# First sweep of a graph and attention layer: ScalarE's order of work, the softmax sum, the broadcast of the receivers, and the roots of the variances

### What is the reference?

```python
xn = _layernorm(x, axis=-1)                                   # x: 50000 x 256
# messages of 12500 edges, sorted by receiver (dst)
cut = 0.5 * (jnp.cos(edge_weight * jnp.pi / CUTOFF) + 1.0)
W = (edge_feats @ W_dist + b_dist) * cut[:, None]
msgs = embed_table[node_z][senders] * W
agg = jax.ops.segment_sum(msgs, receivers, num_segments=50000)
gnn = jnp.concatenate([xn, agg], axis=1) @ W_comb + b_comb
# linear attention over all nodes: one softmax over the 50000 keys of each feature
xr = rmsnorm(xn, g_pre)
q, k, v = jnp.split(xr @ w_qkv, 3, axis=-1)
k = jax.nn.softmax(k, axis=-1)                                # with 4 memory keys ahead
context = jnp.einsum('bhdn,bhen->bhde', k, v)
x = x + gnn + rmsnorm(out @ w_out + b_out, g_out) + xn
# then a feed-forward on the rows that score highest
```

### Which lines change?

- The normalization on ScalarE moves behind the copy of the merged messages and the exponentials.
- `xr` gets a column of ones, and the product that forms `acc` has 257 columns instead of 256; the last one is the softmax sum. The exponential no longer sums, and the small update of `denom` is gone.
- The row of receivers in PSUM, which had been a product of ones with a diagonal that VectorE built in each step (two passes in f32), is now two bf16 products of a broadcast column with the identity, for the upper and lower byte of the receiver.
- The two roots for a pair of blocks are formed without the two reciprocals; the chain is spread between the row statistics at the step's start, and the scale and bias of the normalization come from there.
- The target row of a merged message is formed in three small instructions instead of four, and the copy of the edge ends is made once for four tiles, at the end of the step.

```diff
 
-        xr = la(4, J, C)
+        xr = la(4, J, C + 4)
         xs_a = la(4, 2, 2, BLOCK, dt=BF16)
...
         bn = la(8, 6)
-        pair = la(2, 12, 8)
+        pair = la(2, 7, 8)
...
         newton_a = la(2, 2, 8)
+        root_a = la(2, 8)
...
         decay = la(4)
-        row_sum = la(4)
-        denom = la(1)
-        acc = la(C)
+        acc = la(C + 4)
...
+        dst_hl = la(2, NT, dt=BF16)
...
-        diag = la(2, P)
...
                     k = t.ring(4)
-                    wait(pool, ends_ready, t.n + 1)
+                    wait(pool, ends_ready, t.of(1, 4) + 1)
 
                     wait(pool, emb_in[k], t.of(16, 4))
-                    wait(pool, lead_step, (t - 3).of(4, 1))
+                    wait(pool, lead_step, (t - 3).of(3, 1))
...
-                b = s + 1
-                if b.within(NB):
-
-                    n, k4, h = rows_of(b), b.ring(4), b.ring(2) * J
-                    pr = pair[:, k4 // 2]
-                    wait(act, scale_step, b.of(4, 2) + 4)
-                    wait(act, x_in[k4], b.of(16, 4) + 16)
-                    wait(act, sums_ready, (b - 3).n)
-                    for j in range(J):
-                        ins = sc.activation(xr[0:n, k4, j], x_r[0:n, k4, j], ACT.Identity, scale=pr[0:n, 7, h + j:h + j + 1], bias=pr[0:n, 9, h + j:h + j + 1])
-                    ins.then_inc(normed, 1)
...
                     wait(act, keys_ready, b.n + 1)
                     wait(act, max_step, 3 * b.n + 3)
                     wait(act, et_ready, (b - 1).n)
-                    sc.activation(e_t[:, b.ring(2), 0:w], psum[2][:, 0:w], ACT.Exp, bias=neg_max[:, k:k + 1], accum_out=row_sum[:, k:k + 1])
+                    sc.activation(e_t[:, b.ring(2), 0:w], psum[2][:, 0:w], ACT.Exp, bias=neg_max[:, k:k + 1])
 
                     sc.activation(decay[:, k:k + 1], run_max[:, (k - 1) % 4:(k - 1) % 4 + 1], ACT.Exp, bias=neg_max[:, k:k + 1]).then_inc(exp_ready, 1)
+                b = s + 1
+                if b.within(NB):
+
+                    n, k4, h = rows_of(b), b.ring(4), b.ring(2) * J
+                    pr = k4 // 2
+                    wait(act, scale_step, b.of(2, 2) + 1)
+                    wait(act, x_in[k4], b.of(16, 4) + 16)
+                    wait(act, sums_ready, (b - 3).n)
+                    for j in range(J):
+                        ins = sc.activation(xr[0:n, k4, j, 0:C], x_r[0:n, k4, j], ACT.Identity, scale=pow_out[0:n, pr, 1, h + j:h + j + 1], bias=pair[0:n, pr, 5, h + j:h + j + 1])
+                    ins.then_inc(normed, 1)
                 t = s - 1
                 if t.within(NT):
                     wait(act, contrib_ps, t.n + 1)
@@ -889,7 +889,7 @@
...
-            v.memset(denom, 0.0)
+            v.memset(xr, 1.0)
...
+            v.tensor_copy(ident_b[:], ident[:])
+            chain(v.tensor_scalar(ei[:, 0], ends[:, 0], 0xFF00, None, ALU.bitwise_and))
+            chain(v.tensor_scalar(ei[:, 1], ends[:, 0], 0xFF, None, ALU.bitwise_and))
+            v.tensor_copy(dst_hl[:, 0], ei[:, 0])
+            chain(v.tensor_copy(dst_hl[:, 1], ei[:, 1]))
...
             def step_a(s):
+                p = s + 1
+                root = p.ring(2) == 0 and p.within(NB)
+                kr, turns, built = p.ring(4) // 2, p.of(3, 2), p.of(2, 2)
                 b = s - 3
                 if b.within(NB):
 
@@ -947,93 +955,88 @@
                     wait(dve, exp_ready, b.n + 1)
                     wait(dve, sums_ready, b.n + 1)
                     wait(dve, acc_step, b.n)
-                    v.scalar_tensor_tensor(denom, denom, decay[:, kb:kb + 1], row_sum[:, kb:kb + 1], ALU.mult, ALU.add)
-                    v.scalar_tensor_tensor(acc, acc, decay[:, kb:kb + 1], psum[4][:, 0:C], ALU.mult, ALU.add).then_inc(acc_step, 1)
-                b = s + 3
-                if b.within(NB):
-                    n = rows_of(b)
-                    wait(dve, x_in[b.ring(4)], b.of(16, 4) + 16)
-                    for j in range(J):
-                        ins = v.bn_stats(bn[0:n, 4 * b.ring(2) + j], x_r[0:n, b.ring(4), j])
-                    if b.ring(2) == 1:
-                        ins.then_inc(stats_step, 1)
-                p = s + 1
-                root = p.ring(2) == 0 and p.within(NB)
-                kr, turns = p.ring(4) // 2, p.of(3, 2)
+                    v.scalar_tensor_tensor(acc[:, 0:C + 1], acc[:, 0:C + 1], decay[:, kb:kb + 1], psum[4][:, 0:C + 1], ALU.mult, ALU.add).then_inc(acc_step, 1)
                 if root:
                     wait(dve, seed_ready, p.of(1, 2) + 1)
                     v.scalar_tensor_tensor(newton_a[:, kr], pow_in[:, kr], -0.5, seed_a[:, kr], ALU.mult, ALU.mult).then_inc(newton_step, 1)
+                x = s + 3
+                if x.within(NB):
+                    wait(dve, x_in[x.ring(4)], x.of(16, 4) + 16)
+                    stat_rows(x, 0)
+                if root:
+                    wait(dve, newton_step, turns + 1)
+                    v.tensor_tensor(newton_a[:, kr], newton_a[:, kr], seed_a[:, kr], ALU.mult).then_inc(newton_step, 1)
+                if x.within(NB):
+                    stat_rows(x, 1)
+                if root:
+                    wait(dve, newton_step, turns + 2)
+                    wait(dve, normed, (p - 2).n)
+                    v.scalar_tensor_tensor(pow_out[:, kr], newton_a[:, kr], 1.5, seed_a[:, kr], ALU.add, ALU.mult).then_inc(newton_step, 1)
+                if x.within(NB):
+                    stat_rows(x, 2)
+                if root:
+                    wait(dve, newton_step, turns + 3)
+                    v.scalar_tensor_tensor(pair[:, kr, 5], pair[:, kr, 0], -0.5, pow_out[:, kr, 1], ALU.mult, ALU.mult).then_inc(scale_step, 1)
+                    v.tensor_tensor(root_a[:, kr], pow_in[:, kr, 1], pow_out[:, kr, 1], ALU.mult).then_inc(scale_step, 1)
+                if x.within(NB):
+                    ins = stat_rows(x, 3)
+                    if x.ring(2) == 1:
+                        ins.then_inc(stats_step, 1)
+                if root:
+                    wait(dve, scale_step, built + 2)
+                    v.tensor_tensor(rms[:, bass.ds(p.n * J, 2 * J)], root_a[:, kr], pow_out[:, kr, 0], ALU.mult)
 
                 q = s + 2
                 stats = q.ring(2) == 0 and q.within(NB)
-                kq, at, done = q.ring(4) // 2, q.of(5, 2), q.of(4, 2)
+                kq, at = q.ring(4) // 2, q.of(5, 2)
                 pq = pair[:, kq]
                 b = s - 1
                 if b.within(NB):
                     w, kb = rows_of(b) * J, b.ring(4)
                     wait(dve, keys_ready, b.n + 1)
                     v.tensor_reduce(blk_max[:, kb:kb + 1], psum[2][:, 0:w], AX.X, ALU.max).then_inc(max_step, 1)
-                if root:
-                    wait(dve, newton_step, turns + 1)
-                    v.tensor_tensor(newton_a[:, kr], newton_a[:, kr], seed_a[:, kr], ALU.mult).then_inc(newton_step, 1)
                 if stats:
 
                     wait(dve, stats_step, at + 1)
-                    v.tensor_tensor(pq[:, 0], bn[:, :, 1], bn[:, :, 4], ALU.add)
-                    v.tensor_tensor(pq[:, 1], bn[:, :, 1], bn[:, :, 4], ALU.subtract)
-                    v.tensor_tensor(pq[:, 2], bn[:, :, 2], bn[:, :, 5], ALU.add).then_inc(stats_step, 1)
+                    v.tensor_tensor(pq[:, 0:2].rearrange("p f e -> p e f"), bn[:, :, 1:3], bn[:, :, 4:6], ALU.add)
+                    v.tensor_tensor(pq[:, 2], bn[:, :, 1], bn[:, :, 4], ALU.subtract).then_inc(stats_step, 1)
                 t = s + 1
                 if t.within(NT):
 
-                    k = t.ring(2)
                     wait(dve, attr_tr, (t - 1).n)
-                    wait(dve, dst_row, (t - 1).n)
-                    v.tensor_copy(attr_c[:, k, 0:RBF], attr[:, bass.ds(t.n, 1), :])
-                    v.tensor_scalar(diag[:, k], ident[:], dst_f[:, bass.ds(t.n, 1)], None, ALU.mult).then_inc(edge_cols, 1)
-                if root:
-                    wait(dve, newton_step, turns + 2)
-                    v.scalar_tensor_tensor(pow_out[:, kr], newton_a[:, kr], 1.5, seed_a[:, kr], ALU.add, ALU.mult).then_inc(newton_step, 1)
+                    v.tensor_copy(attr_c[:, t.ring(2), 0:RBF], attr[:, bass.ds(t.n, 1), :]).then_inc(edge_cols, 1)
                 if stats:
                     wait(dve, stats_step, at + 2)
-                    v.scalar_tensor_tensor(pq[:, 3], pq[:, 1], 0.25, pq[:, 1], ALU.mult, ALU.mult).then_inc(stats_step, 1)
+                    v.scalar_tensor_tensor(pq[:, 3], pq[:, 2], 0.25, pq[:, 2], ALU.mult, ALU.mult).then_inc(stats_step, 1)
                 if (s - 1).within(NB):
                     wait(dve, max_step, 3 * (s - 1).n + 1)
                     p_ = (kb - 1) % 4
                     v.tensor_tensor(run_max[:, kb:kb + 1], blk_max[:, kb:kb + 1], run_max[:, p_:p_ + 1], ALU.max).then_inc(max_step, 1)
                 if stats:
                     wait(dve, stats_step, at + 3)
```

(133 more changed lines are left out.)

### What did one profiled run look like?

How to read it: one execution, slowest core, us unless ns; L and a number is a source line. 1 busy time by engine, 2 the same in 40 slices (tenths; PEclk the granted TensorE clock), 3 DMA queues, 4 the chain that set the end, 5 groups by cost and what they waited for, 6 DMA issues and landing times.

```text
span 3113.9 us, 72086 instructions
## 1 busy us (share of the span) xinstructions
PE 2533.6 (81%) x17324; PEld 1857.5 (60%) x17324; DVE 2459.6 (79%) x8413; ACT 1552.3 (50%) x4183; POOL 1828.8 (59%) x1496
## 2 busy tenths in 40 slices
PE   5599999999977777777777722659999999999998
PEld 1366666666656666666666612436666666666666
DVE  7588888888859999999999977646666766766764
ACT  0477677777727777777777740023322322332331
POOL 1366666666567777777777810046565566665563
PEclk7699999999989999999999955579999999999999
DMA  8866656655568989999899840023233232232231
GB/s 262 100 170 171 173 169 169 170 169 169 155 163 217 225 224 220 226 227 219 223 225 224 211 86 0 0 48 78 73 76 76 71 78 76 70 79 75 71 80 46
DMA packets 336447, 433.27 MB, mean 139 GB/s; under 512 B 179629, under 2 KB 257774, under 8 KB 336254
## 3 DMA queue, kind: packets, MB, share of 16 engines
q1 hardware_dynamic: 204382, 290.33, 30.2%
q0 software_dynamic: 106624, 128.86, 22.4%
q10 hardware_dynamic: 25376, 13.31, 2.3%
HBM read 251.42 MB, written 155.23 MB: 131 GB/s over the span
## 4 chain that ended last, share of the span: by engine, by line
PE 41%; DVE 30%; issue 16%; DVEq 4%; DMA 4%; ACT 4%; POOL 0%; ACTq 0%; SPq 0%; POOLq 0%
PE bank L1424 40%; DVE area L1147 4%; DVE area L1166 4%; DVE area L1206 3%; ACT area L755 2%; DVE area L1127 2%; DVE area L1115 2%; DVE area L1137 2%; DVE area L957 2%; DVEq L454 2%; DMA area<-area 2%; DMA slot_tab<-area 1%; DVEq L453 1%; PE bank L1466 1%; DVE area L1269 1%
## 5 line engine op out<-in xcount | busy, mean ns | idle before, releaser
L641 POOL DMA_INDIRECT area<-agg_tab,area x392 | 613.7, 1566 | 116.9 <-issue 104.9
L841 ACT ACTIVATE area<-bank,b_c 128x512 f32<-128x512 f32 x392 | 269.5, 687 | 721.4 <-PE bank L1424 721.4
L1424 PE MATMUL bank<-area,w_s 128*128 128x512 bf16 x2352 | 520.4, 381 | 40.0 <-DMA area<-area 37.5
L1424 PE MATMUL bank<-w_s,area 128*128 128x256 bf16 x4704 | 521.4, 273 | 0.0
L1424 PEld LDWEIGHTS bank<-w_s,area 128*128 128x128 bf16 x4704 | 460.3, 98 | 63.5
L672 POOL DMA_INDIRECT area<-layer_out,area x196 | 206.6, 1054 | 455.6 <-issue 224.6
L1424 PEld LDWEIGHTS bank<-area,w_s 128*128 128x128 bf16 x2352 | 227.8, 98 | 321.7 <-issue 46.5
L1424 PE MATMUL bank<-g_f,area 128*128 128x256 f32 (+1 forms) x784 | 236.1, 454 | 207.4 <-ACT area L796 207.4
L1424 PE MATMUL bank<-area 128*128 128x256 f32 (+5 forms) x1678 | 335.0, 318 | 69.0 <-DVE area L915 26.3
L1424 PEld LDWEIGHTS bank<-area 128*128 128x128 f32 (+3 forms) x1678 | 247.4, 167 | 140.4 <-issue 65.4
L1424 PEld LDWEIGHTS bank<-g_f,area 128*128 128x128 f32 (+1 forms) x784 | 166.8, 224 | 248.0 <-issue 116.4
(11 more groups left out here) (289 smaller groups left out, 4934.5 us busy)
## 6 DMA issues: line engine op xcount, KB each, us to landing
area<-in_x SPq DMA_DIRECT2D x194, 512.0 KB, 3.3
xs_tab<-area SPq DMA_DIRECT2D x98, 512.0 KB, 2.9
area<-xs_tab SPq DMA_DIRECT2D x98, 512.0 KB, 5.8
layer_out<-area SPq DMA_DIRECT2D x97, 512.0 KB, 6.3
agg_tab<-area ACTq DMA_DIRECT2D x1, 12800.0 KB, 60.8
area<-agg_tab,area POOLq DMA_INDIRECT x392
area<-layer_out,area POOLq DMA_INDIRECT x196
area<-row_tab,area POOLq DMA_INDIRECT x196, 3.0
```

The source lines that it names most:

```text
L641: g.indirect_dma_start(x_r[:, k, j], None, agg_tab, bass.IndirectOffsetOnAxis(ap=idx_b[:, k, j:j + 1], axis=0), bounds_check=TABLE - 1, co ...
L841: sc.activation(h_f[:, m % 4], psum[2 + m % 4][:], ACT.Gelu_apprx_tanh, bias=b1_c[:, m:m + 1]).then_inc(h_act, 1)
L1424: return t_.matmul(o, lhs, rhs, start=first, stop=last)
```

### How fast was the old version?

| what | value |
|---|---|
| median of 3 runs | 3113.51 us (3112.2 to 3114.91) |
| the profiled execution | 3115.65 us, its span 3113.9 us |
| busy over the span: PE, DVE, ACT, POOL | 81%, 79%, 50%, 59% |
| 560 to 700 us (first sweep): PE, PEld, DVE, ACT, POOL busy | 126.76, 95.88, 124.38, 99.27, 85.13 us |
| the same stretch: granted TensorE clock, DMA share | 1.00, 0.61 |
| mean granted TensorE clock of the span | 0.923 |

### What was expected?

TensorE was to bound the first sweep at 7.0 us a step, with VectorE no longer setting the pace. 98 x (0.5 + 0.15 - 0.05) = 59 us less, plus 4 us, took 3113.5 to 3059 us, range 3032 to 3090.

### Did it help?

New time over old: 1.021, so slower.

The changed kernel takes 3178.43 us (3177.01 to 3179.32) against 3112.86 us of the kernel before (3110.08 to 3114.91), each the median of 4 runs: a ratio of 1.021, 95% interval 1.0197 to 1.0223. It is slower by 66 us, where 54 us less was forecast.

What follows compares the result with a forecast made beforehand.

Steps and rivals of the forecast that it cites:

- the sum: Whole kernel: 98 x (0.5 + 0.15 - 0.05) = 59 us less, plus 4 us, from 3113.5 to 3059 us.
- The strongest way to the other side: First sweep: gather and seed waits stall VectorE, TensorE waits 0.7 us a step, about 3125 us; chance of slower 0.05.
- TensorE's wait for ScalarE's copy of the merged messages gone: First sweep: the copy moves ahead of four normalizations, gaining 0.5 of TensorE's 0.6 us wait a step.
- The broadcast of the receivers as bf16 products: First sweep, TensorE: two bf16 products replace 0.39 us of f32 product a step, 0.15 us gained.
- VectorE lighter by 1.1 to 1.2 us a step: First sweep: VectorE then needs under 6.5 us a step and no longer sets the pace; alone this would not pay.
- 0.05 us a step taken back for the new waits: First sweep: waits for ScalarE's seed and later gathers, mostly taken by VectorE's slack, cost 0.05 us a step.
- 4 us of setup: Setup: a fill of `xr` and a few small instructions add an estimated 4 us.
- The size of the first sweep's gain: First sweep: 59 us less over 98 steps, before 4 us added; the step would be 7.0 us, from 7.6.

### Why was the prediction wrong?

It forecast 3059 us with a range of 3032 to 3090, and the time is 3178.43 us. The kernel before took 3112.86 us, and 3111.61 us on the chip of the further runs. The first sweep gained what was forecast and a little more; the second one, which the change doesn't touch, lost twice as much.

- **The step that failed: the sum had terms for the first sweep and its setup only, and left the rest of the program at what it had been.** The second sweep, whose source is untouched, takes 135.0 us more (905.7 to 1040.7 us from first block to last). That is the main cause of the result. The change takes 108 instructions out of VectorE's program ahead of that sweep's loop and so moves the loop's 270 instructions. VectorE then loads the loop's code again at each of 20 jumps back: the queue that brings program code has 134 packets in place of 35, and VectorE stands still for 6.3 us in each turn of the loop with nothing to wait for (4.38 and 1.89 us in one turn), where it was 0.4 us. In all, 135.0 / 20 is 6.75 us a turn. With 20 instructions that only pass a semaphore already reached put in ahead of the loop, the changed kernel takes 3040.77 us, 138 us less, with 35 packets and 905.1 us for the sweep. And with the same 20 put into the kernel before, with nothing of the change, it takes 3245.75 us (a single run) in place of 3111.61, with 135 packets and 1038.4 us.
- **The strongest way to the other side** was named as stalls of VectorE in the first sweep, waiting for GpSimd's gathers and for ScalarE's seed of the roots, at 3125 us. Those waits are there, 7.5 and 21.8 us in 320 us, and cost nothing that can be seen, as TensorE was busy for 153.70 of 160 us. The time did end on the other side, but by a way that the prediction didn't name.
- **TensorE's wait for ScalarE's copy of the merged messages gone, 0.5 us a step.** Right in mechanism: 25.1 us of wait in 320 became none. With ScalarE's old order put back, and the second sweep's loop held at its old place by 108 instructions in both kernels, the wait returns (16.4 us) and the kernel takes 3104.45 us in place of 3045.71, 58.7 us more. By the spans of the normalizations the order is worth 55 us, or 0.56 us a step.
- **The broadcast of the receivers as bf16 products, 0.15 us a step.** Two f32 passes took 0.39 us of busy time a step, and half of that, as estimated, would have been 0.2 us gained and not 0.15. Two bf16 products take 12.9 us in 47 steps, 0.27 us, so that 0.11 us are gained.
- **VectorE lighter by 1.1 to 1.2 us a step, and not worth anything alone.** Its busy time fell from 284.66 us in 42 steps (6.8) to 277.15 us in 47 (5.9), 0.9 us a step and so less than forecast. All that isn't ScalarE's order took 24 us off the first sweep, 0.24 us a step, of which the bf16 products can be 0.11. Whether the remainder is VectorE's wasn't run apart.
- **0.05 us a step taken back for the new waits, 4 us of setup.** No loss by the waits can be seen. The first normalization starts 4.2 us later, near the 4 us.
- **The size of the first sweep's gain:** 59 us less 4 were forecast. The second sweep begins 71.8 us sooner, and the kernel with 20 instructions put in is 71 us faster than the kernel before. The step is 6.8 us and not 7.0. Without the reload the forecast would have been 18 us too high and the time within its range.

The granted clock of the second sweep, 0.95 before and 0.86 after, could be taken for the cause, a cost of the fuller first sweep. It isn't: the kernel before with 20 instructions put in has the old first sweep and the same 0.86, and the changed kernel with 20 put in has the new first sweep, 0.93, and the old length of the second one.

The Trainium skill, "Runtime: NRT & Kernel Launch", section "Instruction fetch mechanics", says that most engines hold 32 KiB of code, 512 instructions, in blocks of 256, and that a jump to code outside of what is held waits for a DMA. The trace agrees on the wait, with 4.38 us at one jump back. It doesn't agree on the block: with the loop's first instruction at place 827 or 955 of VectorE's program the kernel is slow, at 847 or 935 it isn't, and a body of 270 can't spill over two blocks of 256 at both of the slow places, which lie 128 apart.

### What carries over to other kernels?

A change to the number of instructions of one stage moves the code of every later stage on that engine. Where a later loop is long (here 270 instructions), count the instructions ahead of it and compare the packets of the instruction queue, before and after. Idle time of several us put down to "issue" once per turn, just behind the last instruction of a loop's body, together with packets of code in that stretch, is a loop that is loaded anew. A few instructions more or fewer ahead of the loop can take it away: here 20 were worth 138 us, about twice the 71 us that the whole change was worth. A slower stage whose source didn't change should be checked for this before its clock or its memory is blamed.

### What did the runs show of the hardware?

- The second sweep's loop on VectorE, 270 instructions, stays loaded where it begins at instruction 847 or 935 of VectorE's program and not where it begins at 827 or 955. 20 instructions ahead of it make the difference, in either direction. Where it doesn't stay, each turn of four blocks takes about 6.75 us more, and five packets of about 8 KB are read.
- Other loops of the same engine, of 252 to 302 instructions from jump to jump, in the first and third sweep, showed no such packets: the total was 35 in each kernel whose second sweep's loop stayed.
- The waits on a semaphore already reached cost about 0.1 us for each instruction that they build into. From the last normalization to the second sweep's first maximum it is 30.5 us in the changed kernel, 32.6 us with 20 such instructions and 41.4 us with 108.
- After a pause of 5.00 us TensorE ran 24 bf16 products of 256 columns in 5.15 us at a granted clock of 0.50; the same 24 took 2.79 us at 1.00. A lower mean clock of a sweep (0.86 in place of 0.95) was here an effect of another engine's standstills and not the cause of the lost time.
